# Expanding expert picks with products over 64 partitions, and subtracting half of the low parts on VectorE

## The chip, the cores and the metric

The kernel runs on one NeuronCore of a Trainium2 chip. The number that counts is the device time of one execution in microseconds (us). The engines that matter are TensorE (PE in the profile: its matmuls, and as PEld its weight loads), VectorE (DVE) and ScalarE (ACT). GpSimd (POOL) works in the setup only, and SyncE (SP) issues the transfers. SBUF is the on-chip memory of 128 partitions. PSUM is the memory of eight banks that TensorE writes, each 128 partitions by 512 numbers in f32.

## The reference, cut to what matters

The input is 16 batches of 256 tokens by 256 numbers. A causal attention is added to it, and then an expert layer, in which each of 8 heads picks 8 of 4096 experts for each token:

```python
xn = _rmsnorm(x, norm_w)
q = (xn @ w_q.T).reshape(b, t, H, 2, DK)
sim1 = jnp.einsum('bthd,hkd->bthk', q[..., 0, :], keys[:, :, 0, :])
sim2 = jnp.einsum('bthd,hkd->bthk', q[..., 1, :], keys[:, :, 1, :])
s1, i1 = jax.lax.top_k(sim1, K)
s2, i2 = jax.lax.top_k(sim2, K)
all_idx = (i1[..., :, None] * NKEYS + i2[..., None, :]).reshape(b, t, H, K * K)
all_sc = (s1[..., :, None] + s2[..., None, :]).reshape(b, t, H, K * K)
fs, pk = jax.lax.top_k(all_sc, K)
fi = jnp.take_along_axis(all_idx, pk, axis=-1)
hidden = jax.nn.gelu(jnp.einsum('btd,bthkd->bthk', xn, expert_down[fi]), approximate=False)
hidden = hidden * jax.nn.relu(fs)
return jnp.einsum('bthk,bthkd->btd', hidden, expert_up[fi])
```

Here `NKEYS` is 64, `K` is 8, and the 64 picks of a token (8 heads by 8) are a sparse row of weights over the 4096 experts.

## The kernel before

The kernel gathers nothing. It multiplies every token with all 4096 experts, applies Gelu, multiplies by a dense array `s_all` that is zero where a token did not pick the expert, and multiplies by the up weights. The products are f16, and what needs more precision is split into a high and a low f16 part.

**The pipeline.** The work of a batch passes through five stages, named in `STAGES` (L288): `front` (attention and similarities), `pick` one iteration later (top-k, and the building of `s_all`), `dense` two iterations later, and `tail` three later. Each engine has its own program, in which the loop of `passes` (L291) calls `body` for iterations 0 to 18. A body has 16 slots `k`. The order within an engine is that of the code, and semaphores join the engines. In the middle of the run one iteration holds the dense stage of one batch, the pick stage of the next and the front of the one after.

**The dense stage.** Slot `k` works on pair number `k` of 128-expert tiles: 256 experts by 256 tokens, which fill one of three PSUM banks `h_ps`. TensorE fills the bank with 12 matmuls (L1006). ScalarE applies Gelu in place (L439, two instructions). One slot later VectorE multiplies the bank by `s_all` in place (`times_weight`, L819). ScalarE then writes the high part `w_hi` as f16 (`high_part`, L422). One slot after that TensorE subtracts `w_hi` from the bank by a matmul of `minus16`, the negative identity, with `w_hi` (L1012), and ScalarE writes what is left as `w_lo` (`low_part`, L429). One more slot later TensorE multiplies `w_hi` and `w_lo` by the up weights (`product_with_up`, L988 and L990, 12 matmuls). A bank can be filled again, three slots later, once its low part is read. In ScalarE's slots 0 to 7 `high_part` of the pair before comes last, behind Gelu, the low part and the copies of the front stage; in slots 8 to 15 it comes ahead of the copies of the pick stage.

**The pick stage.** After the top-k searches, VectorE encodes each of a token's 64 picks as a row number (0 to 127) and a column number (0 to 31) of a 128 by 32 array of experts, with a weight in two f16 parts. At slot 5 TensorE turns these codes (L1024) so that partitions 0 to 63 hold the 64 picks of token n and partitions 64 to 127 those of token n + 128. ScalarE copies them out to `codes_t` (L463) and `weights_t` (L468). `weights_t` has places for both tokens on every partition; GpSimd has set it to zero once (L370), and only a partition's own token is written. Then come eight groups of 16 token pairs, VectorE's at slots 7 to 14 (`one_hot`, L788) and TensorE's at slots 8 to 15. For each pair VectorE makes `hot_a` (L796, one-hot rows, 128 wide), `hot_j` (L800, one-hot columns) and `hot_b` (L805, one-hot columns times weights, 64 wide: 32 columns for either token). TensorE multiplies them (L1038): 128 rows of `hot_a` by 64 columns of `hot_b`, once for each weight part. Since half of `hot_b` is zero, one product over 128 partitions gives the arrays of two tokens side by side. A group is 32 matmuls, 16 into each of two banks, and ScalarE copies both banks to `s_all` (L481).

**The front stage around it.** At slots 3 and 4 ScalarE runs the softmax (L504), between two loads of its function table, one for Exp and one to return to Gelu. At slot 7 VectorE runs the Newton steps of the layer norm (L667 to L669) and the normalisation (L565), ahead of its first group of one-hots.

## Time and profile before

| | |
|---|---|
| time, median of 3 runs | 1248.16 us (1247.35 to 1249.68) |
| the profiled execution's own time | 1250.31 us |
| its span | 1248.5 us |
| mean granted TensorE clock | 0.952 |
| TensorE matmuls busy | 1114.5 us, 89% |
| TensorE weight loads busy | 923.8 us, 74% |
| VectorE busy | 1055.5 us, 85% |
| ScalarE busy | 839.6 us, 67% |
| GpSimd busy | 57.5 us, 5% |

The span is the profiled execution from its first to its last instruction. Busy times are sums of the instructions' durations. On one engine an instruction can begin before the record of the one ahead has ended (the matmul records by 0.16 us, VectorE's by about 0.1 us), so what an instruction takes from its engine is read from the distance between starts. An idle time that ends with a wait is put down to the instruction that released it.

### The profile page before, as it was taken

The page shows a single profiled execution, that of the slowest core. Times are in us where ns is not written, and L with a number is a line of the kernel's source. Part 1 is how long each engine was busy: PE and PEld are TensorE (multiplying, and loading weights), DVE is VectorE, ACT ScalarE, POOL GpSimd, SP SyncE. Part 2 cuts the span into 40 slices and gives each one's busy share as a digit, 9 for nine tenths or more (in the row PEclk, how much of TensorE's full clock was granted, in tenths as well). Part 3 has the DMA queues.
Part 4 walks back from the last instruction along what each step waited for, and adds up shares of the span by engine and source line. Part 5 has one row for each costly group of instructions (what it writes and reads, how often), then busy time and mean ns, then how long its engine had stood idle before and what let it go on. Part 6 is the DMA issues. An engine that isn't in the chain of part 4 may idle for free.

```text
span 1248.5 us, 30557 instructions
## 1 busy us (share of the span) xinstructions
PE 1114.5 (89%) x11848; PEld 923.8 (74%) x11848; DVE 1055.5 (85%) x3863; ACT 839.6 (67%) x1664; POOL 57.5 (5%) x33
## 2 busy tenths in 40 slices
PE   7006449999999999999999999999999999998998
PEld 5004337888888888888888888888888888887887
DVE  1099898989989898989898998989898989899732
ACT  2007257777777777777777777777777777776775
POOL 1424240000000000000000000000000000000000
PEclk9557679999999999999999999999999999999999
DMA  9900000000000000000000000000000000000000
GB/s 232 184 0 1 17 1 18 2 27 2 27 2 1 27 2 27 2 27 2 27 2 27 2 27 2 2 27 2 27 2 27 2 27 2 11 1 11 2 10 9
DMA packets 25808, 26.46 MB, mean 21 GB/s; under 512 B 1216, under 2 KB 25664, under 8 KB 25664
## 3 DMA queue, kind: packets, MB, share of 16 engines
q1 hardware_dynamic: 25664, 24.52, 8.1%
q8 instruction: 93, 1.52, 0.5%
q14 instruction: 51, 0.42, 0.1%
HBM read 20.32 MB, written 4.19 MB: 20 GB/s over the span
## 4 chain that ended last, share of the span: by engine, by line
PE 64%; DVE 18%; ACT 8%; issue 5%; SPq 4%; DMA 1%; ACTq 0%; DVEq 0%
PE bank L1006 21%; PE bank L988 12%; PE bank L1038 9%; PE bank L990 6%; PE bank L1119 6%; PE bank L1012 3%; DVE hot_a L796 3%; SPq L315 3%; DVE hot_b L805 2%; PE bank L1076 2%; PE bank L1103 2%; ACT bank L439 2%; ACT L504 1%; PE bank L1083 1%; PE bank L1057 1%
## 5 line engine op out<-in xcount | busy, mean ns | idle before, releaser
L1006 PE MATMUL bank<-z,down_t 128*128 128x256 f16 x3072 | 379.5, 274 | 8.5 <-ACT w_lo L429 8.5
L988 PE MATMUL bank<-up,w_hi 128*128 128x256 f16 x2048 | 349.7, 273 | 1.9 <-DVEq L839 1.9
L1006 PEld LDWEIGHTS bank<-z,down_t 128*128 128x128 f16 x3072 | 292.6, 98 | 65.9 <-ACT w_lo L429 20.4
L439 ACT ACTIVATE bank<-bank,gelu_scale 128x256 f32<-128x256 f32 x512 | 207.7, 444 | 175.6 <-PE bank L1006 173.2
L990 PE MATMUL bank<-up,w_lo 128*128 128x256 f16 x1024 | 279.5, 273 | 0.0
L819 DVE TENSOR_TENSOR bank<-bank,s_all 128x512 f32<-128x512 f32 x256 | 177.5, 693 | 88.5 <-ACT bank L439 83.2
L988 PEld LDWEIGHTS bank<-up,w_hi 128*128 128x128 f16 x2048 | 199.6, 98 | 49.8 <-issue 2.1
L481 ACT ACTIVATE s_all<-bank,s_scale 128x512 f32<-128x512 f32 x256 | 161.9, 684 | 81.8 <-PE bank L1038 80.8
L422 ACT ACTIVATE w_hi<-bank 128x512 f16<-128x512 f32 x256 | 154.9, 605 | 32.1 <-DVE bank L819 31.6
L1038 PE MATMUL bank<-hot_b,hot_a 128*128 128x64 f16 x4096 | 143.7, 195 | 29.4 <-DVE hot_b L805 25.4
L1038 PEld LDWEIGHTS bank<-hot_b,hot_a 128*128 128x128 f16 x4096 | 138.4, 99 | 39.0 <-DVE hot_b L805 33.5
L805 DVE TENSOR_TENSOR hot_b<-hot_j,weights_t 128x2048 f16<-128x2048 f16 x128 | 158.6, 1239 | 4.4
L796 DVE TENSOR_TENSOR hot_a<-codes_t,col 128x2048 f16<-128x2048 f16 x128 | 157.2, 1228 | 2.2 <-PE bank L1038 2.1
L429 ACT ACTIVATE w_lo<-bank 128x512 f16<-128x512 f32 x256 | 153.0, 598 | 1.0 <-PE bank L1012 1.0
L990 PEld LDWEIGHTS bank<-up,w_lo 128*128 128x128 f16 x1024 | 100.2, 98 | 11.8
L1119 PE MATMUL bank<-keys_q,z 128*128 128x512 f16 x384 | 96.1, 389 | 7.4 <-DVE z L891 7.4
L1012 PE MATMUL bank<-w_hi,minus 128*128 128x512 f16 x256 | 97.3, 380 | 4.0 <-ACT w_hi L422 3.3
L702 DVE FIND_INDEX8 top_at<-top,sims 128x8 uint16<-128x64 f32 x512 | 100.1, 219 | 0.0
L704 DVE MAX8 top<-sims 128x8 f32<-128x64 f32 x512 | 67.8, 210 | 0.7 <-ACT sims L416 0.4
L1057 PE MATMUL bank<-ident,normed 128*128 128x128 f32 x128 | 20.7, 286 | 53.4 <-DVE normed L565 53.4
L1119 PEld LDWEIGHTS bank<-keys_q,z 128*128 128x128 f16 x384 | 34.1, 100 | 40.8 <-issue 11.4
L800 DVE TENSOR_TENSOR hot_j<-codes_t,col 128x512 f16<-128x512 f16 x128 | 57.4, 449 | 0.0
(125 smaller groups left out, 1087.3 us busy)
## 6 DMA issues: line engine op xcount, KB each, us to landing
x_in<-in_x SPq DMA_DIRECT2D x16, 256.0 KB, 3.2
q_t<-in_ctx SPq DMA_DIRECT2D x16, 256.0 KB, 3.1
s_all<-in_L_ffn_expert_down SPq DMA_DIRECT2D x2, 2048.0 KB, 23.3
s_all<-in_L_ffn_expert_up SPq DMA_DIRECT2D x2, 2048.0 KB, 32.4
out_dram<-x SPq DMA_DIRECT2D x16, 256.0 KB, 2.2
up<-in_L_ffn_w_q SPq DMA_DIRECT2D x1, 2048.0 KB, 10.5
up<-in_L_ffn_keys SPq DMA_DIRECT2D x2, 256.0 KB, 5.9
up<-in_L_xattn_w_q SPq DMA_DIRECT2D x1, 256.0 KB, 2.9
```

The costliest lines, as they stand in the source:

```text
L422: nc.scalar.activation(w_hi[:, n % WBUF].rearrange("p e t -> p (e t)"), h_ps[n % HBUF][:], ACT.Copy).then_inc(w_hi_ready, 1)
L429: nc.scalar.activation(w_lo[:, n % WBUF].rearrange("p e t -> p (e t)"), h_ps[n % HBUF][:], ACT.Copy).then_inc(w_lo_ready, 1)
L439: g = nc.scalar.activation(tile, tile, ACT.Gelu, scale=gelu_scale[:, 2 * k + e : 2 * k + e + 1])
L481: s = nc.scalar.activation(tiles[:, :, :, at : at + HG], s_ps[half][:].rearrange("p (n t j) -> p t j n", t=NT, n=HG), ACT.Copy, scale=s_sc ...
L796: hot.add(nc.vector.tensor_tensor(hot_a[:, g % 2].rearrange("p t (c e) -> p t c e", e=2), every(0, P), pairs(col[:]).unsqueeze(1).to_broad ...
L805: nc.vector.tensor_tensor(hot_b[:, g % 2].rearrange("p t q (z c) -> p t (q z) c", z=NT), hot_j[:].unsqueeze(2).to_broadcast(runs), weights ...
L819: nc.vector.tensor_tensor(tile, tile, s_all[:, of % 2, 2 * j : 2 * j + 2, :].rearrange("p e t -> p (e t)"), ALU.mult).then_inc(w_ready, 1)
L988: mm(acc[t], w_hi[:, (n - UP_LAG) % WBUF, e, cols], up[:, 2 * j + e, part, :], start=(j == 0 and e == 0 and t == 0 and part == 0), stop=Fa ...
L990: u = mm(acc[t], w_lo[:, (n - UP_LAG) % WBUF, e, cols], up[:, 2 * j + e, 0, :], start=False, stop=last, skip_group_check=True)
L1006: h = mm(h_ps[n % HBUF][:, e * NTOK : (e + 1) * NTOK], down_t[:, gp, a, j * P : (j + 1) * P], z16[:, (it + 1) % 3, zp, a, :], start=(e == ...
L1038: m = mm(o, hot_a[:, g % 2, i, :], hot_b[:, g % 2, i, part, :], start=(part == 0), stop=(part == 1))
L1119: m = mm(f_ps[c][:, :], z16[:, b % 3, zp, a, t * P : (t + 1) * P], keys_q[:, kp, a, c * BANK : (c + 1) * BANK], start=(j == 0), stop=(j == ...
```

## The change: what it does

Two things are changed together.

The pick expansion works on 64 partitions at a time. `hot_b` loses the half that was zero, so it is 32 columns wide for each weight part, and VectorE's instruction for a group writes 1024 numbers on a partition in place of 2048. For each token pair and weight part TensorE now issues two matmuls in place of one, with 64 partitions and 32 columns each: the first uses partitions 0 to 63 and writes `s_ps[0]`, the second partitions 64 to 127 and writes `s_ps[1]`. A group has 64 matmuls and 64 weight loads in place of 32 and 32. `weights_t` is half as large, written by one ScalarE instruction, and needs no zeroing. All other matmuls keep using 128 partitions.

For pairs with an odd number `n` the low part is made by VectorE: `low_part` of its program subtracts `w_hi` from the bank and writes `w_lo` as f16. TensorE's subtraction and ScalarE's copy are left out for these pairs. The instruction stands first in VectorE's odd slots, ahead of `times_weight`, and waits for `w_hi`. The semaphore `w_lo_ready` becomes two, one for even and one for odd pairs.

```diff
--- before.py
+++ after.py
@@ -51,7 +51,6 @@
     NSIM = 2 * NHEAD * NKEY
     BANK = 512
     GT = 16
-    HG = GT // 2
     NG = P // GT
     SLOTS = NPAIR
     TURN_AT = 5
@@ -133,11 +132,11 @@
         wexp = sb("wexp", [P, NT])
         winv = sb("winv", [P, NT])
         codes_t = sb("codes_t", [P, 2, P, 2], F16)
-        weights_t = sb("weights_t", [P, P, 2, NT, 2], F16)
+        weights_t = sb("weights_t", [P, P, 2, 2], F16)
         token_scale = sb("token_scale", [P, 3, NT])
         hot_a = sb("hot_a", [P, 2, GT, P], F16)
 
-        hot_b = sb("hot_b", [P, 2, GT, 2, NT * NE], F16)
+        hot_b = sb("hot_b", [P, 2, GT, 2, NE], F16)
         hot_j = sb("hot_j", [P, GT, NE], F16)
 
         work = hot_a[:, 0].rearrange("p c t -> p (c t)")
@@ -244,7 +243,8 @@
         w_ready = sem("w_ready")
         w_hi_ready = sem("w_hi_ready")
         low_made = sem("low_made")
-        w_lo_ready = sem("w_lo_ready")
+        w_lo_even = sem("w_lo_even")
+        w_lo_odd = sem("w_lo_odd")
         up_done = sem("up_done")
         dve_final = sem("dve_final")
         out_ready = sem("out_ready")
@@ -367,7 +367,6 @@
             st.add(nc.gpsimd.memset(minus16[:], 0.0))
             st.add(nc.gpsimd.memset(causal[:], 0.0))
             st.add(nc.gpsimd.memset(ident_bf[:], 0.0))
-            st.add(nc.gpsimd.memset(weights_t[:].rearrange("p c q t e -> p (c q t e)"), 0.0))
             st.add(nc.gpsimd.iota(col[:], [[1, P]], base=0, channel_multiplier=0,
                                   allow_small_or_imprecise_dtypes=True))
             st.add(nc.gpsimd.iota(ranks[:], [[1, K], [0, 2]], base=0, channel_multiplier=0,
@@ -424,10 +423,10 @@
 
             def low_part(n):
 
-                act.wait_ge(low_made, n + 1)
+                act.wait_ge(low_made, n // 2 + 1)
                 after(act, up_done, n + 1 - WBUF)
                 nc.scalar.activation(w_lo[:, n % WBUF].rearrange("p e t -> p (e t)"), h_ps[n % HBUF][:],
-                                     ACT.Copy).then_inc(w_lo_ready, 1)
+                                     ACT.Copy).then_inc(w_lo_even, 1)
 
             def body(it, stages):
                 for k in range(SLOTS):
@@ -439,7 +438,7 @@
                             g = nc.scalar.activation(tile, tile, ACT.Gelu,
                                                      scale=gelu_scale[:, 2 * k + e : 2 * k + e + 1])
                         g.then_inc(gelu_ready, 1)
-                    if lagged(stages, k, LOW_LAG):
+                    if lagged(stages, k, LOW_LAG) and n % 2 == 0:
                         low_part(n - LOW_LAG)
                     if "front" in stages and k == 9:
                         act.wait_ge(front_filled, it * FILLS + 8)
@@ -463,12 +462,10 @@
                             nc.scalar.activation(
                                 codes_t[:].rearrange("p q t e -> p (q t) e"),
                                 turned[:, 0 : 2 * P].unsqueeze(2).to_broadcast([P, 2 * P, 2]), ACT.Copy)
-                            for t in range(NT):
-                                rows = slice(t * NPICK, (t + 1) * NPICK)
-                                w = nc.scalar.activation(
-                                    weights_t[rows, :, :, t, :],
-                                    turned[rows, 2 * P : 4 * P].rearrange("p (q t) -> p t q", q=2).unsqueeze(
-                                        3).to_broadcast([NPICK, P, 2, 2]), ACT.Copy)
+                            w = nc.scalar.activation(
+                                weights_t[:],
+                                turned[:, 2 * P : 4 * P].rearrange("p (q t) -> p t q", q=2).unsqueeze(
+                                    3).to_broadcast([P, P, 2, 2]), ACT.Copy)
                             w.then_inc(picks_t_ready, 1)
                         if k in S_AT:
                             g = S_AT.index(k)
@@ -476,11 +473,10 @@
                                 after(act, w_ready, (b - 1) * NPAIR)
                             act.wait_ge(s_filled, b * NG + g + 1)
                             tiles = s_all[:, (it + 1) % 2].rearrange("p j (t n) -> p t j n", t=NT)
-                            for half in range(2):
-                                at = g * GT + half * HG
+                            for t in range(NT):
                                 s = nc.scalar.activation(
-                                    tiles[:, :, :, at : at + HG],
-                                    s_ps[half][:].rearrange("p (n t j) -> p t j n", t=NT, n=HG), ACT.Copy,
+                                    tiles[:, t, :, g * GT : (g + 1) * GT],
+                                    s_ps[t][:].rearrange("p (n j) -> p j n", n=GT), ACT.Copy,
                                     scale=s_scale[:, 0:1])
                             s.then_inc(s_stored, 1)
                     if "front" in stages:
@@ -801,12 +797,10 @@
                     hot_j[:].rearrange("p t (c e) -> p t c e", e=2), every(1, NE),
                     pairs(col[:, 0:NE]).unsqueeze(1).to_broadcast([P, GT, NE // 2, 2]), ALU.is_equal))
                 hot.met()
-                runs = [P, GT, 2 * NT, NE]
+                runs = [P, GT, 2, NE]
                 nc.vector.tensor_tensor(
-                    hot_b[:, g % 2].rearrange("p t q (z c) -> p t (q z) c", z=NT),
-                    hot_j[:].unsqueeze(2).to_broadcast(runs),
-                    weights_t[:, cols].rearrange("p t q z e -> p t (q z) e").unsqueeze(3).to_broadcast(
-                        [P, GT, 2 * NT, NE // 2, 2]), ALU.mult).then_inc(hot_ready, 1)
+                    hot_b[:, g % 2], hot_j[:].unsqueeze(2).to_broadcast(runs),
+                    weights_t[:, cols].unsqueeze(3).to_broadcast([P, GT, 2, NE // 2, 2]), ALU.mult).then_inc(hot_ready, 1)
 
             def times_weight(it, k):
 
@@ -820,12 +814,22 @@
                                         s_all[:, of % 2, 2 * j : 2 * j + 2, :].rearrange("p e t -> p (e t)"),
                                         ALU.mult).then_inc(w_ready, 1)
 
+            def low_part(n):
+
+                dve.wait_ge(w_hi_ready, n + 1)
+                after(dve, up_done, n + 1 - WBUF)
+                nc.vector.tensor_tensor(w_lo[:, n % WBUF].rearrange("p e t -> p (e t)"), h_ps[n % HBUF][:],
+                                        w_hi[:, n % WBUF].rearrange("p e t -> p (e t)"),
+                                        ALU.subtract).then_inc(w_lo_odd, 1)
+
             def body(it, stages):
                 pick = Steps(dve, dve_pick, (it - 1) * C_PICK)
                 hot = Steps(dve, dve_hot, (it - 1) * C_HOT)
                 fin = Steps(dve, dve_final, (it - 3) * C_FINAL)
                 b = it
                 for k in range(SLOTS):
+                    if lagged(stages, k, LOW_LAG) and k % 2:
+                        low_part((it - 2) * NPAIR + k - LOW_LAG)
                     if lagged(stages, k, 1):
                         times_weight(it, k)
                     if "tail" in stages and k == 3:
@@ -973,11 +977,15 @@
                     t.then_inc(down_turned, 1)
                 pe.wait_ge(down_lo_ready, NE * ND // 4)
 
+            def low_part_done(n):
+
+                pe.wait_ge(w_lo_odd if n % 2 else w_lo_even, n // 2 + 1)
+
             def product_with_up(it, k):
 
                 n = (it - 2) * NPAIR + k
                 j = (k - UP_LAG) % NPAIR
-                after(pe, w_lo_ready, n - UP_LAG + 1)
+                low_part_done(n - UP_LAG)
                 if j == 0:
                     after(pe, out_ready, it - 2)
                 for t in range(NT):
@@ -998,7 +1006,8 @@
 
                         if k == 0:
                             pe.wait_ge(z_lo_ready, it - 1)
-                        after(pe, w_lo_ready, n - HBUF + 1)
+                        if n >= HBUF:
+                            low_part_done(n - HBUF)
                         for e in range(2):
                             j = 2 * k + e
                             terms = [(gp, zp, a) for gp, a in ((0, 0), (0, 1), (1, 0), (1, 1)) for zp in range(2 - gp)]
@@ -1007,7 +1016,7 @@
                                        z16[:, (it + 1) % 3, zp, a, :], start=(e == 0 and i == 0),
                                        stop=(i == len(terms) - 1), skip_group_check=True)
                         h.then_inc(h_filled, 1)
-                    if lagged(stages, k, LOW_LAG):
+                    if lagged(stages, k, LOW_LAG) and n % 2 == 0:
                         pe.wait_ge(w_hi_ready, n - LOW_LAG + 1)
                         mm(h_ps[(n - LOW_LAG) % HBUF][:], minus16[:],
                            w_hi[:, (n - LOW_LAG) % WBUF].rearrange("p e t -> p (e t)"),
@@ -1032,11 +1041,11 @@
                             else:
                                 pe.wait_ge(s_stored, b * NG + g)
                             for i in range(GT):
-
-                                o = s_ps[i // HG][:, i % HG * NT * NE : (i % HG + 1) * NT * NE]
                                 for part in range(2):
-                                    m = mm(o, hot_a[:, g % 2, i, :], hot_b[:, g % 2, i, part, :],
-                                           start=(part == 0), stop=(part == 1))
+                                    for t in range(NT):
+                                        rows = slice(t * NPICK, (t + 1) * NPICK)
+                                        m = mm(s_ps[t][:, i * NE : (i + 1) * NE], hot_a[rows, g % 2, i, :],
+                                               hot_b[rows, g % 2, i, part, :], start=(part == 0), stop=(part == 1))
                             m.then_inc(s_filled, 1)
                     if "front" in stages:
                         front(it, k)```

On TensorE, the last slot of an iteration in the middle of the run, before (one pair's bank filled, `minus` subtracted, the up products, a group of one-hot products). `w_lo_ready`, `w_hi_ready` and `hot_ready` are the semaphores that it waits for; `x31` counts instructions alike:

```order
L1006 MATMUL bank<-z,down_t 128x256 x11
L1012 MATMUL bank<-w_hi,minus 128x512 [waits w_hi_ready]
L988 MATMUL bank<-up,w_hi 128x256 [waits w_lo_ready]
L988 MATMUL bank<-up,w_hi 128x256
L990 MATMUL bank<-up,w_lo 128x256
L988 MATMUL bank<-up,w_hi 128x256 x2
L990 MATMUL bank<-up,w_lo 128x256
L988 MATMUL bank<-up,w_hi 128x256 x2
L990 MATMUL bank<-up,w_lo 128x256
L988 MATMUL bank<-up,w_hi 128x256 x2
L990 MATMUL bank<-up,w_lo 128x256
L1038 MATMUL bank<-hot_b,hot_a 128x64 [waits s_stored,hot_ready]
```

The same slot after the change, where L1015 fills the bank, L996 and L998 are the up products, and L1047 is the one-hot product:

```order
L1015 MATMUL bank<-z,down_t 128x256 [waits w_lo_even]
L1015 MATMUL bank<-z,down_t 128x256 x11
L996 MATMUL bank<-up,w_hi 128x256 [waits w_lo_even]
L996 MATMUL bank<-up,w_hi 128x256
L998 MATMUL bank<-up,w_lo 128x256
L996 MATMUL bank<-up,w_hi 128x256 x2
L998 MATMUL bank<-up,w_lo 128x256
L996 MATMUL bank<-up,w_hi 128x256 x2
L998 MATMUL bank<-up,w_lo 128x256
L996 MATMUL bank<-up,w_hi 128x256 x2
L998 MATMUL bank<-up,w_lo 128x256
L1047 MATMUL bank<-hot_b,hot_a 128x32 [waits s_stored,hot_ready]
```

The subtraction by `minus` is gone from this odd slot (even slots keep it), and the one-hot products go from 32 of 64 columns to 64 of 32 columns (the row shown is the first of them, and another row counts the 63 that follow).

On VectorE, the end of slot 6 and the beginning of slot 7 before (statistics of the layer norm, the multiplication by `s_all`, the first steps towards the reciprocal root):

```order
L650 BN_STATS stats<-x 128x6 [waits dve_front]
L650 BN_STATS stats<-x 128x6
L654 BN_AGGR mean_var<-stats 128x2 [waits dve_front]
L654 BN_AGGR mean_var<-stats 128x2
L819 TENSOR_TENSOR bank<-bank,s_all 128x512 [waits gelu_ready]
L565 TENSOR_SCALAR var<-mean_var 128x2 [waits dve_front]
```

And after the change, where L813 is the multiplication:

```order
L646 BN_STATS stats<-x 128x6 [waits dve_front]
L646 BN_STATS stats<-x 128x6
L650 BN_AGGR mean_var<-stats 128x2 [waits dve_front]
L650 BN_AGGR mean_var<-stats 128x2
L821 TENSOR_TENSOR w_lo<-bank,w_hi 128x512 [waits up_done,w_hi_ready]
L813 TENSOR_TENSOR bank<-bank,s_all 128x512 [waits gelu_ready]
L561 TENSOR_SCALAR var<-mean_var 128x2 [waits dve_front]
```

The low part of pair 5 (L821) now stands ahead of the multiplication of pair 6 and of the Newton steps, and waits for `w_hi` of pair 5.

## Rows read from the trace of the kernel before

**Rows 1.** The page: busy time of each engine.
```profile
PE 1114.5 (89%) x11848; PEld 923.8 (74%) x11848; DVE 1055.5 (85%) x3863; ACT 839.6 (67%) x1664; POOL 57.5 (5%) x33
```

**Rows 2.** The page: granted TensorE clock in 40 slices, tenths.
```profile
PEclk9557679999999999999999999999999999999999
```

**Rows 3.** First front transposes of an iteration: count, ns, first and last start.
```profile
L1057 PE MATMUL bank<-ident,q_t x48: 272/273/273, 324.0 to 1068.4; 128*128 128x128 f32 x48
```

**Rows 4.** TensorE's waits, 300 to 1200 us: total, times, longest.
```profile
PE bank L1006 <- ACT w_lo L429: 7.3, 12, 0.6
PE bank L1012 <- ACT w_hi L422: 1.9, 3, 1.2
```

**Rows 5.** Chain of waits, 640 to 700 us: start, us, what.
```profile
675.08 0.44 ACT bank L439
675.52 0.51 ACT w_lo L429
...
681.35 0.52 ACT w_lo L429
681.92 1.49 PE bank L1006 x12
688.70 0.70 DVE bank L819
...
693.99 1.24 DVE hot_b L805
695.27 1.11 PE bank L1038 x32
```

**Rows 6.** Groups by shape, 300 to 1150 us: busy us, mean ns.
```profile
L805 DVE TENSOR_TENSOR hot_b<-hot_j,weights_t 128x2048 f16<-128x2048 f16 x100 | 122.5, 1225 | 3.4
...
L1038 PE MATMUL bank<-hot_b,hot_a 128*128 128x64 f16 x3232 | 110.9, 193 | 1.5 <-DVE hot_b L805 0.2
...
L758 DVE TENSOR_TENSOR hot_a<-hot_a 128x1024 f16<-128x1024 f16 x13 | 9.0, 692 | 0.4
```

**Rows 7.** Timeline of TensorE, 640 to 705 us: start, us, instructions.
```profile
655.91 1.10 PE L1038 MATMUL bank<-hot_b,hot_a 128*128 128x64 f16 x32
656.84 1.48 PE L1006 MATMUL bank<-z,down_t 128*128 128x256 f16 x12
658.15 0.38 PE L1012 MATMUL bank<-w_hi,minus 128*128 128x512 f16 x1
658.37 0.38 PE L988 MATMUL bank<-up,w_hi 128*128 128x256 f16 x2
...
665.85 1.89 PE L1076 MATMUL bank<-normed_t,wqk 128*128 128x256 f32 x8
667.57 0.38 PE L988 MATMUL bank<-up,w_hi 128*128 128x256 f16 x2
...
694.88 0.27 PE L990 MATMUL bank<-up,w_lo 128*128 128x256 f16 x1
```

**Rows 8.** Timeline of TensorE in the setup.
```profile
24.30 7.25 PE L954 MATMUL bank<-up 128*128 128x64 f32 x64
```

**Rows 9.** Timeline of ScalarE in slot 6.
```profile
687.85 0.81 ACT L439 ACTIVATE bank<-bank,gelu_scale 128x256 f32<-128x256 f32 x2 [0.91 <-PE bank L1006]
688.58 0.60 ACT L429 ACTIVATE w_lo<-bank 128x512 f16<-128x512 f32 x1
689.06 0.61 ACT L422 ACTIVATE w_hi<-bank 128x512 f16<-128x512 f32 x1
```

**Rows 10.** Timeline of VectorE: idle time in brackets with what ended it.
```profile
684.29 0.70 DVE L819 TENSOR_TENSOR bank<-bank,s_all 128x512 f32<-128x512 f32 x1 [2.21 <-ACT bank L439]
...
701.79 0.68 DVE L891 SCALAR_TENSOR_TENSOR z<-bank,z 128x512 f16<-128x512 f32 x1
702.39 0.69 DVE L819 TENSOR_TENSOR bank<-bank,s_all 128x512 f32<-128x512 f32 x1
```

**Rows 11.** Timeline of TensorE, iteration 1, first one-hot group.
```profile
154.00 1.89 PE L1038 MATMUL bank<-hot_b,hot_a 128*128 128x64 f16 x32 [12.08 <-DVE hot_b L805]
```

## The prediction

> **What bounds the kernel now.** I read the page first. TensorE is busy for 1114.5 of 1248.5 us and VectorE for 1055.5 [rows 1], and the clock is at its upper level, 2.4 GHz, in nearly every slice after the seventh [rows 2]. The waits say which of the two decides: between 300 and 1200 us TensorE's matmuls wait 7.3 us for `w_lo` and 1.9 us for `w_hi` [rows 4], so in the repeated part TensorE's own stream is the bound, with small exceptions. An iteration takes 67.67 us: the 48 transposes are 12 iterations of 4, from 324.0 to 1068.4, so 744.4 over 11 [rows 3]. The chain of waits shows the exceptions, two stretches of each iteration that leave TensorE. In slots 3 and 4 the chain runs through ScalarE's Gelu, low part, softmax and back, until `w_lo` lets TensorE begin slot 5 at 681.92. From slot 6 it runs through VectorE's multiplication at 688.70, the Newton steps and the first one-hot group, until TensorE begins that group at 695.27 [rows 5]. The last up product ahead of that group begins at 694.88 and occupies 0.11 us, so TensorE then waits 0.28 us [rows 7].
>
> **Subtractions leave TensorE.** One L1012 takes 658.37 - 658.15 = 0.216 us (rounded there to 0.22) of the stream [rows 7]. 128 of the 256 go, 8 in an iteration, in its odd slots: 27.6 us at most. How much of it counts is read stretch by stretch.
>
> - Slots 9, 11, 13, 15 and 1 lie where TensorE follows itself: 5 x 0.216 = 1.08 us gained.
> - Slots 3 and 4 are ScalarE's chain. Slot 3's subtraction is not on it, but the odd low part is: 0.51 us of L429 at 675.52 [rows 5] is gone. Gain 0.5 us, in place of 0.216.
> - Slot 5: 0.216 us gained.
> - Slot 7 is in VectorE's chain, and a new wait comes in there (next part).
>
> **VectorE's new instruction and its place.** The nearest row is L891, which also reads a bank and writes f16: it starts at 701.79 and the next one at 702.39, so 0.60 us of the engine [rows 10]. The multiplication itself is of the same kind, so I take 0.60, with 0.5 to 0.7 as bounds. `hot_b` becomes a 128x1024 f16 product, 692 ns like L758 in place of 1225 [rows 6]: 0.53 us saved for each of 8 groups. In an iteration VectorE gains 4.26 us and pays 4.80, so its load rises by 0.5 us only, and 2.21 us of idle time in slot 6 alone [rows 10] cover that.
>
> What counts is the wait at slot 7. VectorE's low part of pair 5 stands first there and needs `w_hi` of pair 5, which ScalarE makes last in its slot 6: behind the Gelu of pair 6 (687.85) and the low part of pair 4, from 689.06 to 689.67 [rows 9]. Behind the waiting instruction stand the multiplication of pair 6, all Newton steps and the first one-hot group, for which TensorE waits. Before, the multiplication began at 688.70 [rows 5]; now it begins at about 689.67 + 0.60 = 690.27, 1.57 us later. The first group's `hot_b` gives 0.53 back, so TensorE begins that group 1.05 us later relative to slot 6. Bounds: 0.2, if other work on the chain gives way, to 1.6. The same wait exists in slot 5 (low part of pair 3), but VectorE then waits for the next Gelu anyway, 2.21 us [rows 10], so it costs nothing. In slots 9 to 15 and 1, 3 VectorE is behind and `w_hi` long there.
>
> Sum of one iteration: -1.08 - 0.5 - 0.22 + 1.05 = -0.75 us. There are 14 with all stages: -10.5 us. Iterations 16 and 17 lack the front stage and its chains: 16 x 0.216 = -3.5 us. In iteration 1 the one-hot groups are paced by VectorE, and TensorE waits 12.08 us for the first [rows 11]: 8 x 0.53 = 4.3, of which I take -4. ScalarE's odd low parts and its halved copy of weights lie elsewhere beside other work, and the zeroing on GpSimd in the setup is beside the first loads: nothing. Without the one-hot matmuls the change is worth -18 us.
>
> **The one-hot matmuls.** A group now takes 656.84 - 655.91 = 0.93 us for 32 matmuls, 29 ns each [rows 7]. This equals 64 columns at 2.4 GHz, 26.7 ns, and a little. Afterwards it is 64 matmuls of 32 columns, and no row shows a matmul on 64 partitions. 120 groups lie on TensorE's path (iterations 2 to 16).
>
> What bounds a short matmul may be its weight load. With f32 weights the same 64 columns take 7.25 / 64 = 113 ns [rows 8], while 256 f32 columns take 667.57 - 665.85 = 1.72 us for 8, or 215 ns each [rows 7], so 64 columns alone would need 54. The f32 row is thus bound by loading 128 columns of weights. For f16 the load is at most the 29 ns seen, and a quarter of 113, 28 ns, would lie just under it. So a shorter moving side gains nothing if a load takes that long: 64 loads one behind the other keep 64 x 29 = 1.86 us, and the group doubles, +0.93 us. If the halves of the array load and multiply at the same time, the two streams of 32 steps take 0.93 us as before. I take the second: the two halves share neither partitions nor banks, so nothing in the program orders them.
>
> There is a third cost, at the two ends of each group, where the array goes from 128 partitions to 64 and back: 240 such places. A one-hot matmul's record lasts 193 ns [rows 6] while starts are 29 ns apart: 164 ns lie under the followers. If at a change of shape the followers must wait for the last one's end, 0.164 us is exposed. Bounds: 0, and 0.26 if a weight load's 0.1 us comes behind it too. I take 0.164, the nearest row: 240 x 0.164 = +39 us.
>
> The trace has no change of shape, and so can't confirm what follows. The Trainium skill, "TensorEngine Tiling (Array Packing)", under "Key Properties", states that different tiles load and multiply in parallel, and also that changing the tiling mode drains TensorE: both terms as I chose them. By the first alone the sum would be -18 us, by both it is +21.
>
> **Sum.** Against the profiled execution's own time: 1250.3 - 18 + 39 = 1271.3 us. The median lies 2.15 us below that execution (1248.16), so the forecast is **1269 us**, slower by 1.7%.
>
> **Rivals.**
>
> *A: the halves run side by side and a change of shape costs little.* Then 1250.3 - 18 - 2.15 = 1230 us, faster by 1.4%. For it: nothing in the trace shows a drain, and TensorE goes without a gap from f32 to f16 and from 512 to 256 columns [rows 7]. Against it: those rows never change the number of partitions. It decides the sign: the change is faster when one change of shape costs under 18 / 240 = 75 ns. Were the pair of products even shorter than 29 ns, VectorE would set the pace: its load has little room left after the wait at slot 7. So I put no time under 1215.
>
> *B: the halves load their weights one after the other.* Each of 64 products keeps 29 ns: 120 x 0.93 = +112 us, 1250.3 - 18 + 112 - 2.15 = 1342 us, and up to 1381 with the changes of shape on top. For it: the f32 row, and that a weight load starts in this trace only when the matmul before it does (TensorE's stream is in order). Against it: two separate halves.
>
> The Trainium skill, "TensorE: Matmul & The Clock Gate", under "Wait — 56ns, not 53.3ns?", says that starts never come closer than about 25 ns however few the columns. By that the group would be 64 x 25 = 1.6 us and the time 1250.3 - 18 + 80 - 2.15 = 1310, an estimate from that page; the trace's 29 ns at 64 columns neither confirms nor excludes it. It is the same mechanism as B at a lower price.
>
> *C: no gain from the subtractions.* If VectorE's low part delays more places than slot 7 (its bounds taken at 1.6 us there, and as much in slot 5), the -0.75 us of an iteration becomes +1.4, 30 us worse, on top of whatever the matmuls do. Against it: the idle time in slot 6.
>
> **Chances.** Forecast (side by side, changes of shape cost 75 to 260 ns) 0.34; A 0.31; B 0.30 (with the lower price in it); C 0.05. A run of this kernel can tell 0.2% from no change, 2.5 us. The forecast's case includes a small part within that, as does A: same 0.05. Faster: 0.33, nearly all A. Slower: 0.62. The forecast's own range is 1250 to 1292. To leave out no more than 2 in 10 the range goes down to A and up to B without changes of shape: 1224 to 1345.
>
> **What would show it.** Right: the one-hot product's group about 0.93 us from its first to its last start, a gap of some 0.16 us before and after it, 128 subtractions by `minus` in place of 256, a wait of VectorE for `w_hi` at slot 7 and about 1.5 us of TensorE's waiting for the first `hot_b`, an iteration of about 69.5 us. A is right if the gaps are missing and an iteration is near 66.9 us; B if a group takes 1.6 us or more, with iterations near 74 us. The step on slot 7 is wrong if VectorE's first multiplication after the low part starts as early as before.

## The result: 0.2% slower, and the profile after

| | before | changed |
|---|---|---|
| time, median of 8 runs each | 1248.10 us | 1251.08 us (1249.37 to 1255.02) |
| ratio, with 95% interval | | 1.0022 (1.0012 to 1.0031) |
| the profiled execution's own time, span | 1250.31, 1248.5 us | 1255.02, 1253.2 us |
| mean granted TensorE clock | 0.952 | 0.940 |
| TensorE matmuls busy | 1114.5 us | 1109.7 us |
| VectorE busy | 1055.5 us | 1067.2 us |
| ScalarE busy | 839.6 us | 765.4 us |

The profiled execution of the changed kernel was the longest of its eight, so what follows goes by distances within its iterations, which repeat from one to the next. The page of the changed kernel has the same shape as before, with one difference in its groups: two waits that were not there. Columns are as in the rows ahead of the prediction: busy us, mean ns, then idle us ahead and what ended it.

```profile
PE 1109.7 (89%) x15816; PEld 903.7 (72%) x15816; DVE 1067.2 (85%) x3991; ACT 765.4 (61%) x1520; POOL 55.0 (4%) x32
...
L1047 PE MATMUL bank<-hot_b,hot_a 64*128 64x32 f16 x8192 | 123.9, 174 | 45.4 <-DVE hot_b L801 45.0
L821 DVE TENSOR_TENSOR w_lo<-bank,w_hi 128x512 f16<-128x512 f32 x128 | 87.6, 684 | 65.1 <-ACT w_hi L421 64.9
```

TensorE now waits for `hot_b` (the total includes iteration 1, where it did so before, too), and VectorE waits for `w_hi` ahead of its new instruction. The waits of TensorE between 300 and 1200 us, which answer to [rows 4], place it:

```profile
PE bank L1047 <- DVE hot_b L801: 17.6, 12, 1.5
PE bank L1015 <- ACT w_lo L428: 5.9, 12, 0.5
```

Once in each of the 12 iterations TensorE waits 1.5 us for the first one-hot group. Counted from starts, as the 0.28 us was, it is 1.53 us: the last up product starts at 696.07, and the group could start 0.11 us later and a change of shape (0.10 us, below) after that, at 696.28; it starts at 697.81. The iteration, from the first front transposes as in [rows 3]:

```profile
L1066 PE MATMUL bank<-ident,q_t x48: 272/273/273, 324.4 to 1074.1; 128*128 128x128 f32 x48
```

749.7 over 11 gives 68.15 us where there were 67.67. But the iterations are not alike. The timeline of TensorE around the first group, in three neighbouring iterations and in one further on:

```profile
288.62 0.96 PE L1047 MATMUL bank<-hot_b,hot_a 64*128 64x32 f16 x64 [1.47 <-DVE hot_b L801]
...
357.65 0.96 PE L1047 MATMUL bank<-hot_b,hot_a 64*128 64x32 f16 x64 [1.47 <-DVE hot_b L801]
358.54 0.66 PE L1066 MATMUL bank<-ident,normed 128*128 128x128 f32 x4
359.04 1.47 PE L1015 MATMUL bank<-z,down_t 128*128 128x256 f16 x12
...
425.02 0.96 PE L1047 MATMUL bank<-hot_b,hot_a 64*128 64x32 f16 x64 [1.47 <-DVE hot_b L801]
...
697.81 0.96 PE L1047 MATMUL bank<-hot_b,hot_a 64*128 64x32 f16 x64 [1.47 <-DVE hot_b L801]
698.71 0.67 PE L1066 MATMUL bank<-ident,normed 128*128 128x128 f32 x4
699.20 2.74 PE L1015 MATMUL bank<-z,down_t 128*128 128x256 f16 x12
701.73 0.64 PE L996 MATMUL bank<-up,w_hi 128*128 128x256 f16 x2
```

At 359.04 twelve matmuls last 1.47 us, as before the change. At 699.20 the same twelve last 2.74 us: starts 0.21 us apart where they were 0.11, the lower of TensorE's two clocks, 1.2 GHz. This happens behind the wait in every second iteration from 288.62 to 1039.65, and in 7 of the 14 iterations with all stages. From one first group to the next it is 425.02 - 357.65 = 67.37 us, in the other kind 357.65 - 288.62 = 69.03 us, 1.66 us more. The windows over one iteration each show it in the column behind the busy times, the granted clock:

```profile
324.40:392.50 68.10, 66.13 (x987) 54.78 (x986) 63.63 (x250) 46.48 (x94) 0.00 (x0) 1.00 0.04 14
392.50:460.70 68.20, 66.23 (x974) 54.20 (x973) 62.55 (x244) 44.98 (x90) 0.00 (x0) 0.97 0.05 14
```

Before, the clock was 1.00 in every such window from 256 to 1136 us. So an undisturbed iteration is 0.30 us shorter than before, and half of the iterations pay 1.66 us for the clock.

The third thing to read is the one-hot group itself, behind the up products of the slot, to be held against [rows 7]:

```profile
717.27 0.27 PE L998 MATMUL bank<-up,w_lo 128*128 128x256 f16 x1
717.47 0.96 PE L1047 MATMUL bank<-hot_b,hot_a 64*128 64x32 f16 x64
718.37 1.47 PE L1128 MATMUL bank<-keys_q,z 128*128 128x512 f16 x6
```

The last up product starts at 717.27 and would let its follower start 0.11 us later, at 717.38; the group starts at 717.47. Then 64 products take 718.37 - 717.47 = 0.90 us. Together a group costs 0.99 us where it cost 0.93: +0.06, not the +0.33 of the forecast.

### The profile page after: what moved, and what is told of

Read it like the earlier page. It is cut to its first block, busy times and chain, and to the rows that moved or that the text cites. A ratio compares the mean times of both kernels' runs of the same rounds, so it can differ in the third digit from the quotient of the medians.

```text
span 1253.2 us, 38475 instructions
## 1 busy us (share of the span) xinstructions
PE 1109.7 (89%) x15816; PEld 903.7 (72%) x15816; DVE 1067.2 (85%) x3991; ACT 765.4 (61%) x1520; POOL 55.0 (4%) x32
## 4 chain that ended last, share of the span: by engine, by line
PE 66%; DVE 16%; ACT 9%; SPq 4%; issue 4%; DMA 1%; DVEq 0%; ACTq 0%
PE bank L1015 23%; PE bank L996 13%; PE bank L1047 8%; PE bank L1128 7%; PE bank L998 6%; SPq L315 3%; DVE hot_a L792 2%; PE bank L1085 2%; PE bank L1066 2%; ACT bank L438 2%; PE bank L1092 2%; PE bank L1112 2%; ACT L500 1%; PE bank L1021 1%; DVE hot_b L801 1%
## 5 line engine op out<-in xcount | busy, mean ns | idle before, releaser
L1015 PE MATMUL bank<-z,down_t 128*128 128x256 f16 x3072 | 388.8, 278 | 8.0 <-ACT w_lo L428 7.0
L996 PE MATMUL bank<-up,w_hi 128*128 128x256 f16 x2048 | 353.3, 275 | 5.1 <-DVEq L843 5.1
L1015 PEld LDWEIGHTS bank<-z,down_t 128*128 128x128 f16 x3072 | 297.8, 99 | 67.5 <-ACT w_lo L428 15.2
L998 PE MATMUL bank<-up,w_lo 128*128 128x256 f16 x1024 | 280.7, 274 | 0.0
L996 PEld LDWEIGHTS bank<-up,w_hi 128*128 128x128 f16 x2048 | 200.6, 99 | 47.6 <-issue 9.3
L477 ACT ACTIVATE s_all<-bank,s_scale 128x512 f32<-128x512 f32 x256 | 162.0, 684 | 95.9 <-PE bank L1047 95.9
L813 DVE TENSOR_TENSOR bank<-bank,s_all 128x512 f32<-128x512 f32 x256 | 177.4, 693 | 19.2 <-ACT bank L438 13.9
L421 ACT ACTIVATE w_hi<-bank 128x512 f16<-128x512 f32 x256 | 154.7, 604 | 45.8 <-DVE bank L813 45.3
L1047 PEld LDWEIGHTS bank<-hot_b,hot_a 64*128 64x128 f16 x8192 | 111.1, 93 | 75.6 <-DVE hot_b L801 57.7
L792 DVE TENSOR_TENSOR hot_a<-codes_t,col 128x2048 f16<-128x2048 f16 x128 | 159.9, 1249 | 5.4 <-PE bank L1047 5.0
L1047 PE MATMUL bank<-hot_b,hot_a 64*128 64x32 f16 x8192 | 123.9, 174 | 45.4 <-DVE hot_b L801 45.0
L821 DVE TENSOR_TENSOR w_lo<-bank,w_hi 128x512 f16<-128x512 f32 x128 | 87.6, 684 | 65.1 <-ACT w_hi L421 64.9
L998 PEld LDWEIGHTS bank<-up,w_lo 128*128 128x128 f16 x1024 | 100.9, 99 | 12.4
L1128 PE MATMUL bank<-keys_q,z 128*128 128x512 f16 x384 | 98.8, 397 | 7.4 <-DVE z L895 7.4
L801 DVE TENSOR_TENSOR hot_b<-hot_j,weights_t 128x1024 f16<-128x1024 f16 x128 | 92.2, 720 | 4.4
L428 ACT ACTIVATE w_lo<-bank 128x512 f16<-128x512 f32 x128 | 76.5, 597 | 0.5 <-PE bank L1021 0.5
L1066 PE MATMUL bank<-ident,normed 128*128 128x128 f32 x128 | 22.8, 307 | 50.1 <-DVE normed L561 50.1
L1128 PEld LDWEIGHTS bank<-keys_q,z 128*128 128x128 f16 x384 | 33.7, 100 | 43.9 <-issue 13.5
L796 DVE TENSOR_TENSOR hot_j<-codes_t,col 128x512 f16<-128x512 f16 x128 | 53.4, 417 | 0.0
```

Source lines behind the costliest of these rows:

```text
L421: nc.scalar.activation(w_hi[:, n % WBUF].rearrange("p e t -> p (e t)"), h_ps[n % HBUF][:], ACT.Copy).then_inc(w_hi_ready, 1)
L477: s = nc.scalar.activation(tiles[:, t, :, g * GT : (g + 1) * GT], s_ps[t][:].rearrange("p (n j) -> p j n", n=GT), ACT.Copy, scale=s_scale[ ...
L792: hot.add(nc.vector.tensor_tensor(hot_a[:, g % 2].rearrange("p t (c e) -> p t c e", e=2), every(0, P), pairs(col[:]).unsqueeze(1).to_broad ...
L801: nc.vector.tensor_tensor(hot_b[:, g % 2], hot_j[:].unsqueeze(2).to_broadcast(runs), weights_t[:, cols].unsqueeze(3).to_broadcast([P, GT, ...
L813: nc.vector.tensor_tensor(tile, tile, s_all[:, of % 2, 2 * j : 2 * j + 2, :].rearrange("p e t -> p (e t)"), ALU.mult).then_inc(w_ready, 1)
L996: mm(acc[t], w_hi[:, (n - UP_LAG) % WBUF, e, cols], up[:, 2 * j + e, part, :], start=(j == 0 and e == 0 and t == 0 and part == 0), stop=Fa ...
```

## The experiments

Each ran beside the kernel before on one chip. They ask three things: what the wait at slot 7 costs, what makes the clock fall, and what the 64-partition products and the changes of shape cost. In the kernels below, `on_dve(n)` says whether VectorE makes the low part of pair `n`, and the semaphore counts follow from it. The diffs are cut, and `...` stands for what is left out.

**Pair 5 the old way.** The pairs whose low parts VectorE makes are 1, 3, 7, 9, 11, 13 and 15 of each batch:

```diff
+    ON_DVE = (1, 3, 7, 9, 11, 13, 15)
...
-                    if lagged(stages, k, LOW_LAG) and k % 2:
+                    if lagged(stages, k, LOW_LAG) and on_dve(k - LOW_LAG):
                         low_part((it - 2) * NPAIR + k - LOW_LAG)
```

> Edit: pair 5 of each batch (the low part in slot 7) goes back to TensorE's subtraction and ScalarE's copy, the other odd pairs stay on VectorE. Theory T (the loss is VectorE's wait for w_hi in slot 7, 1.47 us of TensorE's idling before the first one-hot group, and the lower clock that follows it in every second iteration): no wait before the first group, no stretch at 1.2 GHz, an iteration of 67.37 - 1.47 + 0.22 = 66.1 us in place of 68.2, and 1251.1 - 14 x 2.1 = 1222 us. Rival U (the clock falls because the 64-partition products or the missing subtractions make TensorE's stream thinner): the wait goes, the low stretches stay, about 67 us an iteration and 1234 us. Rival V (VectorE as a whole is the bound, so the wait only moves): under 5 us of gain, over 1246 us.

Measured: 1223.47 us, ratio to before 0.9799 (0.9783 to 0.9815). Its waits of TensorE from 300 to 1200 us:

```profile
PE bank L1024 <- ACT w_lo L437: 5.9, 12, 0.5
PE bank L1005 <- DVEq L852: 5.1, 2, 3.8
```

The row of the first front transposes of the same kernel, as in [rows 3]:

```profile
L1075 PE MATMUL bank<-ident,q_t x48: 272/273/273, 316.9 to 1044.5; 128*128 128x128 f32 x48
```

No wait for `hot_b` is left (the two for L852, where VectorE reports that it has read the sums of a batch, lie near 1123 and 1179 us, behind the last iteration with all stages), and an iteration is 727.6 / 11 = 66.15 us (expected 66.1). One instruction of 0.6 us, put back, turns 0.2% slower into 2.0% faster. The clock is at its upper level in every window from 200 to 1072 us. VectorE as a whole is not the bound.

**The halves alone.** All low parts the old way, the pick expansion over 64 partitions kept:

```diff
+    ON_DVE = ()
```

> Edit: the pick expansion over 64 partitions is kept, and all low parts are made the old way. Theory T: 8 groups an iteration cost 0.06 us each more than before (+0.48), the 0.28 us wait before the first group goes, since hot_b is 0.53 us shorter: +0.2 us an iteration, and the setup's groups, paced by VectorE, give 3 us back: 1248 to 1251 us, no low clock after 200 us. Rival U (the 64-partition products make the clock fall): low stretches appear as in the changed kernel and the time is over 1258 us.

Measured: 1245.83 us, ratio 0.9979 (0.9969 to 0.9988), 2 us under the expected range's lower end. The row of its first front transposes:

```profile
L1075 PE MATMUL bank<-ident,q_t x48: 272/273/273, 319.4 to 1066.7; 128*128 128x128 f32 x48
```

And the timeline of TensorE around the first group:

```profile
691.67 0.27 PE L1007 MATMUL bank<-up,w_lo 128*128 128x256 f16 x1
691.88 0.96 PE L1056 MATMUL bank<-hot_b,hot_a 64*128 64x32 f16 x64
```

An iteration is 747.3 / 11 = 67.94 us, 0.27 more than before, as expected (+0.2). At 691.88 the first group starts without a wait. The gain lies at the two ends. The transposes that began at 324.0 before [rows 3] begin at 319.4, and from the last of them to the end it is 1243.7 - 1066.7 = 177.0 us where it was 1248.5 - 1068.4 = 180.1. In that end the kernel before has a stretch at 1.2 GHz, too (twelve matmuls at 1149.87 last 2.56 us), behind waits of 1.16 and 1.85 us; here one wait of 1.70 us is left and the same twelve last 1.47. The 64-partition products don't pull the clock down: it is 1.00 in all windows from 200 to 1140 us.

**The low parts alone.** The pick expansion of before, with odd low parts on VectorE. Against the kernel before:

```diff
                 for k in range(SLOTS):
+                    if lagged(stages, k, LOW_LAG) and k % 2:
+                        low_part((it - 2) * NPAIR + k - LOW_LAG)
                     if lagged(stages, k, 1):
                         times_weight(it, k)
```

> Edit: the pick expansion is that of before, and odd low parts are made by VectorE. Theory T: VectorE gets 4.8 us more in an iteration of 67.67 in which it had some 3.4 us without work, and waits 2.2 us for w_hi in slots 5 and 7, so it becomes the bound: about 71.3 us an iteration, 1248 + 14 x 3.6 = 1299 us. Rival V' (the halving of hot_b is not needed, TensorE stays the bound): a wait of 2.0 us before the first group, 67.5 us an iteration plus low clock, 1245 to 1258 us.

Measured: 1291.90 us, ratio 1.0342 (1.0325 to 1.0359). An iteration is 70.85 us (1108.3 - 328.9 over 11; expected 71.3, and 1299 us in all). VectorE is busy for 1130.5 us and TensorE's waits are spread:

```profile
PE bank L1053 <- DVE hot_b L806: 26.1, 18, 2.0
PE bank L1003 <- DVEq L850: 18.4, 13, 3.9
PE bank L1022 <- DVE w_lo L828: 16.3, 14, 2.1
```

Without the halving of `hot_b` VectorE becomes the bound: the chain of work that ended last lies for 61% on VectorE, where it was 16% in the changed kernel. The clock falls in this run, too (0.97 or 0.99 in seven of twelve windows of 68 us from 256 to 1072 us), and is part of the loss. The halves alone are 0.2% faster, the low parts alone 3.4% slower: the halves give VectorE the time, the low parts spend it.

**Useless work in the wait.** The changed kernel, with twelve matmuls ahead of the wait for the first group, whose result nothing reads (the wait for `picks_t_ready` moves ahead of them):

```diff
+    FILLER = 12
...
+                            if g == 0:
+                                pe.wait_ge(picks_t_ready, b + 1)
+                                for i in range(FILLER if "dense" in stages and "front" in stages else 0):
+                                    mm(s_ps[i % 2][:, 0:256], down_t[:, 0, 0, 0:P], z16[:, (it + 1) % 3, 0, 0, :],
+                                       start=True, stop=True)
                             pe.wait_ge(hot_ready, b * NG + g + 1)
...
```

> Edit: the changed kernel with 12 useless matmuls (128x256, 1.31 us) on TensorE ahead of its wait for the first one-hot group, into banks that are free there; in iterations with front and dense stage alone. Nothing else is made shorter. Theory T (the idle time makes the clock fall): the wait is filled, the clock stays at 2.4 GHz in all iterations, 67.4 us each, 1251.1 - 7 x 1.66 = 1239.5 us, faster though there is more work. Rival U (the clock falls for another reason): low stretches stay, 1251 us or more.

Measured: 1239.55 us, ratio 0.9925 (0.9908 to 0.9941). The timeline of TensorE around the first group, with the useless matmuls at L1042:

```profile
686.99 1.47 PE L1042 MATMUL bank<-z,down_t 128*128 128x256 f16 x12
688.63 0.96 PE L1053 MATMUL bank<-hot_b,hot_a 64*128 64x32 f16 x64 [0.17 <-DVE hot_b L802]
```

The row of its first front transposes:

```profile
L1072 PE MATMUL bank<-ident,q_t x48: 272/273/273, 318.5 to 1059.9; 128*128 128x128 f32 x48
```

An iteration is 741.4 / 11 = 67.40 us, and all windows from 200 to 1140 us show a granted clock of 1.00. The first group starts no earlier (1.75 us behind the start of the last up product, in the changed kernel 1.74), and the kernel with more work is 11.5 us faster: 7 x 1.66 = 11.6. So TensorE's idling there is what the fall of the clock depends on, and 11.5 us is the price of the fall in this kernel.

**The low part behind the multiplication.** Only the order within VectorE's odd slots is changed:

```diff
-                    if lagged(stages, k, LOW_LAG) and k % 2:
-                        low_part((it - 2) * NPAIR + k - LOW_LAG)
                     if lagged(stages, k, 1):
                         times_weight(it, k)
+                    if lagged(stages, k, LOW_LAG) and k % 2:
+                        low_part((it - 2) * NPAIR + k - LOW_LAG)
```

> Edit: in VectorE's odd slots the low part stands behind the multiplication by s_all in place of ahead of it; all else is the changed kernel. Theory T (the order within slot 7 makes the wait): the multiplication of pair 6 fills 0.6 us of the time in which VectorE waited for w_hi of pair 5, so the first group's one-hots come 0.6 us earlier, TensorE's wait falls from 1.47 to about 0.87 us; 14 x 0.6 = 8 us, 1243 us if the clock still falls in every second iteration, and 1231 us if it doesn't. Rival (the low part's work, not its wait, is what delays): no change, 1251 us.

Measured: 1231.26 us, ratio 0.9859 (0.9843 to 0.9876).

```profile
683.59 0.27 PE L998 MATMUL bank<-up,w_lo 128*128 128x256 f16 x1
684.74 0.96 PE L1047 MATMUL bank<-hot_b,hot_a 64*128 64x32 f16 x64 [0.88 <-DVE hot_b L801]
```

The wait is 0.88 us in place of 1.47, and none of the 14 iterations has a stretch at 1.2 GHz behind it. An iteration is 734.8 / 11 = 66.80 us (318.2 to 1053.0). The order alone is worth 20 us: 8 by the shorter wait, 12 by the clock.

**One half after the other.** The same 64 products, in another order:

```diff
-                            for i in range(GT):
-                                for part in range(2):
-                                    for t in range(NT):
+                            for t in range(NT):
+                                for i in range(GT):
+                                    for part in range(2):
```

> Edit: the changed kernel with the 64-partition products of a group in another order: the 32 of partitions 0 to 63 first, then the 32 of partitions 64 to 127. Same instructions, same number of changes of shape. Theory S (the halves load and multiply side by side, each needing some 28 ns a product): neighbours on the same half can't overlap, a group takes 64 x 28 = 1.8 us in place of 0.89, an iteration 7.2 us more, some 1360 us. Rival N (a 32-column product takes 14 ns wherever it is, the halves are served in turn): the group stays at 0.89 us and the time at 1251.

Measured: 1342.15 us (one run; 1249.67 before on that chip).

```profile
743.63 1.68 PE L1047 MATMUL bank<-hot_b,hot_a 64*128 64x32 f16 x64
745.25 1.48 PE L1015 MATMUL bank<-z,down_t 128*128 128x256 f16 x12
```

A group takes 1.62 us in place of 0.90. Theory S holds: neighbours on different halves run side by side, neighbours on the same half one behind the other. The time of one product was taken too high: 28 ns gave 1.8 us.

The wait for the first group is 1.47 us here, too, but an iteration is longer (73.1 us without a fall of the clock), and the pattern is another one. These are two neighbouring iterations, and both fall:

```profile
662.37 1.69 PE L1047 MATMUL bank<-hot_b,hot_a 64*128 64x32 f16 x64 [1.47 <-DVE hot_b L801]
...
664.73 2.76 PE L1015 MATMUL bank<-z,down_t 128*128 128x256 f16 x12
...
737.14 1.68 PE L1047 MATMUL bank<-hot_b,hot_a 64*128 64x32 f16 x64 [1.47 <-DVE hot_b L801]
...
739.25 2.72 PE L1015 MATMUL bank<-z,down_t 128*128 128x256 f16 x12
```

In this run 11 of 14 iterations fall, in that of more changes of shape (below) 8 of 14, in the changed kernel 7. So every second one belongs to the changed kernel's iterations, and not to the wait.

**32 columns on the whole array.** The kernel before, each product split in two of 32 columns:

```diff
-                                for part in range(2):
-                                    m = mm(o, hot_a[:, g % 2, i, :], hot_b[:, g % 2, i, part, :],
+                                for t, part in ((0, 0), (0, 1), (1, 0), (1, 1)):
+                                    cols = slice(t * NE, (t + 1) * NE)
+                                    m = mm(o[:, cols], hot_a[:, g % 2, i, :], hot_b[:, g % 2, i, part, cols],
                                            start=(part == 0), stop=(part == 1))
```

> Edit: the kernel before, each one-hot product over 128 partitions by 64 columns split into two of 32 columns; no change of shape, nothing else. It measures what a weight load with a 32-column matmul takes on the whole array. Theory S: some 28 to 29 ns as with 64 columns, since the weight load bounds it: 1.8 us a group, 1248 + 120 x 0.9 = 1356 us. Rival N: 14 ns, 0.93 us a group, 1248 us. Rival of the 25 ns floor: 1.6 us a group, 1328 us.

Measured: 1325.60 us (one run).

```profile
741.26 1.75 PE L1039 MATMUL bank<-hot_b,hot_a 128*128 128x32 f16 x64
742.86 1.46 PE L1120 MATMUL bank<-keys_q,z 128*128 128x512 f16 x6
```

64 products take 1.60 us: 25.0 ns each, where 32 columns at 2.4 GHz would be 13.3 ns. With half of the columns a product is only 4 ns shorter than the 29 ns of [rows 7]. Of the three numbers on record it is the floor's (1.6 us, 1328 us). The Trainium skill, "TensorE: Matmul & The Clock Gate", under "Wait — 56ns, not 53.3ns?", puts it at about 25 ns: the trace agrees.

**More changes of shape.** Three useless products over 128 partitions in each group:

```diff
                             for i in range(GT):
+                                if i in (4, 8, 12):
+                                    mm(s_ps[0][:, i * NE : (i + 1) * NE], hot_a[:, g % 2, i, :],
+                                       hot_b[:, g % 2, i, 0, :], start=True, stop=True)
```

> Edit: the changed kernel with three useless products over all 128 partitions (32 columns) put into each group, after token pairs 4, 8 and 12: three more changes of shape from 128 to 64 partitions and three back; they are overwritten. Theory T (0.10 us on the way to 64 partitions, nothing or little back, 28 ns for the product): a group 0.3 to 0.5 us longer, 1251 + 36 to 60 us. Rival W (the forecast's 0.164 us at each of the six): 1.0 to 1.1 us longer, 1251 + 125 us. Rival Z (the 0.10 us ahead of a group is the wait for its operands, not the change of shape): under 0.1 us, below 1263 us.

Measured: 1329.98 us (one run), between theory T's 1287 to 1311 and rival W's 1376: neither was right, since T put nothing or little on the way back to 128 partitions.

```profile
741.01 0.27 PE L998 MATMUL bank<-up,w_lo 128*128 128x256 f16 x1
741.21 0.36 PE L1050 MATMUL bank<-hot_b,hot_a 64*128 64x32 f16 x16
741.51 0.19 PE L1045 MATMUL bank<-hot_b,hot_a 128*128 128x32 f16 x1
741.63 0.37 PE L1050 MATMUL bank<-hot_b,hot_a 64*128 64x32 f16 x16
...
742.77 1.47 PE L1131 MATMUL bank<-keys_q,z 128*128 128x512 f16 x6
```

A group takes 742.77 - 741.21 = 1.56 us, 0.66 more, and 120 x 0.66 = 79 us is the whole loss. This timeline splits the two costs. From the first of 16 products to the product over 128 partitions it is 0.30 us, that is 8 pairs and one change of shape. From the first of 64 to what follows it is 0.90 us: 32 pairs and one change. The difference, 24 pairs in 0.60 us, gives 25 ns a pair, and leaves 0.10 us for the change back to 128 partitions. The way in was 0.10 us, too (741.21 against 741.01 + 0.11). So each change of shape costs 0.10 us, and a pair of products side by side costs as much as one product with 32 columns over the whole array: 25 ns.

**Pair 2 in place of pairs 3 and 5.** The last kernel follows from the findings. Pairs 3 and 5 go back to TensorE and ScalarE; VectorE takes pair 2, whose low part stands in ScalarE's chain of slots 3 and 4:

```diff
+    ON_DVE = (1, 2, 7, 9, 11, 13, 15)
```

> Edit: VectorE makes the low parts of pairs 1, 2, 7, 9, 11, 13 and 15 of each batch; pairs 3 and 5 go back to TensorE and ScalarE. Theory T: besides what putting pair 5 back gave (1223.5 us), pair 2's low part leaves ScalarE's chain of slots 3 and 4, so TensorE's wait of 0.5 us at the start of slot 5 goes: 0.5 us an iteration less, 1216.5 us. Rival V (VectorE is late in slot 4, its low part of pair 2 delays the encoding of the picks and the next multiplication): no gain or a loss, 1223 to 1230 us.

Measured: 1216.68 us, ratio 0.9741 (0.9724 to 0.9757).

```profile
500.00:565.00 65.00, 65.00 (x978) 53.53 (x976) 62.02 (x246) 46.19 (x92) 0.00 (x0) 1.00 0.05 14
```

The wait for `w_lo` at the start of slot 5 is gone. TensorE is busy for 65.00 of 65 us, and VectorE for 62.02. This version is 2.6% faster than the kernel before.

## Why the prediction was wrong, step by step

The forecast was 1269 us, and 1251 was measured. The sign was right by luck, and the size was seven times too large (+21 us against +3). The steps that failed lie in opposite directions. The one-hot groups were put 31 us too high: 39 us for the changes of shape where the runs show 24, and nothing for the shorter group where they show 16 less. And the fall of the clock behind the new wait, 11.5 us, was put at nothing. With the groups alone put right the sum says 1238 us, faster.

- **What bounds the kernel.** Right for the iterations with all stages. Their times followed from TensorE's stream and the two chains that leave it.
- **The subtractions, stretch by stretch, and VectorE's load.** Right. VectorE's instruction took 0.61 us of the engine and 684 ns in its record, `hot_b` 692 ns. From one pair's filling of its bank to the next, an undisturbed iteration is 0.51 us shorter over slots 3 and 4 (forecast 0.5), 0.22 in slot 5 (0.22), 0.21 in slot 1 (0.22), and 1.04 longer over slots 7 and 8 (1.05, and 0.06 for a group). With all its parts the sum of one iteration was -0.75 us without the one-hot matmuls; with the 8 x 0.06 us that these really cost it is -0.27, and the undisturbed iteration was 67.37 against 67.67, -0.30.
- **The wait at slot 7.** Right, in place and size. VectorE's rows of the changed kernel, the answer to [rows 9, 10]:

```profile
689.76 0.25 DVE L650 BATCH_NORM_AGGREGATE mean_var<-stats 128x2 f32<-128x6 f32 x2
691.18 0.69 DVE L821 TENSOR_TENSOR w_lo<-bank,w_hi 128x512 f16<-128x512 f32 x1 [1.18 <-ACT w_hi L421]
691.79 0.69 DVE L813 TENSOR_TENSOR bank<-bank,s_all 128x512 f32<-128x512 f32 x1
```

TensorE waited 1.47 us for the first group, where the text said 1.5. What the text did not ask is what else a wait of that length does.
- **Iterations 16 and 17.** A smaller miss. The text took 3.5 us off, as if TensorE's stream alone counted there. From the last of the transposes in [rows 3] to the end it was 180.1 us and is 1253.2 - 1074.1 = 179.1, of which 0.3 belong to iteration 15. TensorE's waits there, before and changed:

```profile
PE bank L988 <- DVEq L839: 1.9, 1, 1.9
...
PE bank L996 <- DVEq L843: 3.9, 1, 3.9
PE bank L1015 <- DVE w_lo L821: 1.0, 1, 1.0
```

So in iteration 16 VectorE, with its added low parts, holds TensorE up for longer than before.
- **The missed step that decided the sign: the clock.** The prediction read the granted clock [rows 2] and then priced each wait at its own length. The wait of 1.47 us carried a second price, 1.66 us in 7 of 14 iterations, 11.5 us in all by the kernel with useless work. Without it the changed kernel is 0.7% faster than before (1239.55 us). The sign of the result hangs on this term, which neither the forecast nor a rival held.
- **The price of a change of shape.** This term of the sum was mis-sized, and the size of the result hangs on it. The text took 0.164 us, the part of a one-hot matmul's record that lies under its followers, 240 times, +39 us. It is 0.10 us, +24 us: the next shape starts before the record of the last product is over.
- **The length of a group.** The mechanism, two halves side by side, was right (one half after the other made it 1.62 us), but the 0.93 us for 32 steps of 29 ns was too long. With half of the columns a step falls to the floor of 25 ns, so the stream of a group takes 0.80 us. The two terms belong together: 0.80 + 2 x 0.10 = 1.00 us, +0.06 to +0.07 for each of 120 groups, 8 us in place of 39. With the terms as measured the sum is -10.5 + 8 - 4 - 1.2 + 11.5 = +3.8 us, and +3.0 was measured (the -1.2 is iterations 16 and 17 without their groups; the -4 for iteration 1 was not measured by itself; the halves alone were 4.6 us ahead of the kernel before at the transposes of iteration 4). The argument from the f32 row, that a weight load would keep a product at 28 ns, gave a limit near the true one for a reason that isn't shown: the floor may be the load's or the matmul's.
- **Rival A** had the better sum (1230 us) with the wrong reason, since a change of shape isn't nearly free; with 8 us for the groups it is 1238, and the kernel with useless work ran in 1239.55. **Rival B** is excluded for the change by the order experiment, and right for products on the same half. **Rival C** did not occur.

The Trainium skill, "TensorEngine Tiling (Array Packing)", under "Key Properties", was cited for both terms: that tiles load and multiply in parallel, and that a new tiling mode drains TensorE. The runs agree with the first, 25 ns for a pair. Of the second they show that a change costs 0.10 us; that the array is empty before it isn't shown, since the first product of the new shape starts 0.12 us after one whose record lasts 0.19 us (741.51 and 741.63).

## What to carry to other kernels

When an instruction is moved to an engine with room, look at what its operand waits for and at what stands behind it in the queue: here 0.6 us of work cost 1.2 us of waiting at one of eight places, and from 0.2% slower the kernel came to 2.0% faster when that place was exempted, and to 1.4% faster when two lines were swapped. Where TensorE sets the pace, price a new wait by more than its length, since its clock may fall behind it, and look at neighbouring iterations one by one, as a mean hides that only some of them are slow. Products over 64 partitions save VectorE the zero half of an operand at 0.10 us for each way between the shapes, if neighbours alternate between the halves.

## What the runs showed of the hardware that was not expected

- A wait of 1.47 us on TensorE, in a stream whose only other gap is one of 0.5 us, was followed by a stretch at 1.2 GHz in 7 of 14 iterations; with 0.88 us of waiting, or with matmuls in its place, by none in 14. With iterations of another length and the same wait it was 11 and 8 of 14. What decides which iterations fall is open.
- Two 64-partition products with 32 columns, one on each half, take 25 ns together, 0.80 us for 64. On one half alone 64 take about 1.5 us (1.62 less the change of shape), and over 128 partitions 1.60 us.
- This holds at the lower clock, too. In iteration 1 the changed kernel's window around the group at 156.41 has a granted clock of 0.50, and the group's 64 products lie in 1.04 us; before, a group there had 1.75 us at 157.33 (clock 0.50, too). The timelines of TensorE there, before and changed:

```profile
157.33 1.75 PE L1038 MATMUL bank<-hot_b,hot_a 128*128 128x64 f16 x32 [0.54 <-ACT s_all L481]
...
156.41 1.04 PE L1047 MATMUL bank<-hot_b,hot_a 64*128 64x32 f16 x64 [0.41 <-ACT s_all L477]
```

And the window over the changed kernel's group, with its columns as above:

```profile
156.40:157.50 1.10, 1.04 (x64) 0.94 (x64) 1.10 (x2) 1.10 (x2) 0.21 (x1) 0.50 0.07 15
```

So where the clock is low the halves are faster by far: 32 columns on each half stream in half of the time of 64.
